# Relative cross-attention on one core: projections spread over four slots, exponentials ahead of a copy, reciprocals behind copies

## The chip, the cores and the metric

One Trainium2 chip, one of its cores. The metric is the device time of one execution in microseconds (us); shorter is better. One core has a matrix engine (PE; its weight loads are listed as PEld), a vector engine (DVE), a scalar engine (ACT), GpSimd (POOL) and a sync engine (SP), each with its own in-order instruction stream. Here SP and ACT also issue the DMAs of this stage.

## The reference

A decoder of two layers on x of shape (16, 112, 256), float32, with a context of shape (16, 375, 256). Each block is followed by residual and layer normalisation. Only the cross-attention of the second layer is touched:

```python
q = heads(x @ Wq)                          # 16 heads of 64
sim = (q @ k.T + q @ rel_k[dist]) * SCALE  # 77 text columns, dist = clip(j - i, -16, 16) + 16
out = softmax(sim) @ v + softmax(sim) @ rel_v[dist]
out += softmax(q @ k_image.T * SCALE) @ v_image * (tanh(alpha) + 1)   # 16 columns
out += softmax(q @ k_audio.T * SCALE) @ v_audio * (tanh(beta) + 1)    # 282 columns
x = layernorm(x + out @ Wo + bo)
```

Keys and values of the context were projected in an earlier stage and lie in DRAM.

## The kernel before

The program runs seven stages one after the other, and `cross_attention_relative` is the sixth (the feed-forward `ffn_binary` follows). It works on the 16 sequences b in turn, and on each in four **slots** (quads): a slot n = 4b + quad treats four heads. I call the slots of one sequence q0, q1, q2 and q3. Nothing is planned by a program: the order is written out by hand in one loop over n on each engine.

What a slot does for its four heads, and when:

- `scores(n, p)`, p = 0, 1: q times the keys, two heads each, into the PSUM banks `ps_s`. Pair p may be overwritten once `exponentials(n - 1, p)` is done.
- `row_max(n, p)` on DVE: adds the relative scores `skew` and takes the negated maxima. It needs `skew_loaded`.
- `exponentials(n, p)` on ACT: six activations with row sums.
- `invert(n, p)` on DVE: reciprocals of the sums. `normalise(n, p)` on POOL multiplies the probabilities by them.
- `turn_band(n)` on SP: after `normalise`, writes the text probabilities to DRAM (`scratch_spread`), waits for that write, and reads them back skewed as the 31 columns of the relative band. The read-back sets `band_loaded`.
- Three slots later (`T_LAG`): `turn_probs(n - 3)` transposes the probabilities on PE. It waits for `band_loaded` of slot n - 3. `take_turned` on DVE copies each transposed head out of PSUM.
- Four slots later (`AV_LAG`): `weigh_values(n - 4)` on PE and `take_out(n - 4)` on ACT.

Work for a whole sequence is hung on some of the slots: `project_x(b + 1)` in q0, `project_q(b + 1, 0)` and `(b + 1, 1)` (32 matmuls) both in q1, `relative_keys(b + 1, half)` in q2 and q3 with `take_rel` on ACT, and `project_out(b - 2)` (16 matmuls) at the end of q0, with `add_residual(b - 2)` on DVE behind it and `norm.apply(b - 2)` in q1. All these, and the transposes, share three PSUM banks `ps_r` in the order of the list `uses`; `begin(u)` waits until the use three places earlier has been copied out.

SP's queue is in order too. Its loop is

```python
for n in range(QUADS):
    b, quad = n // NQ, n % NQ
    if b + 1 < B and quad >= 2:
        turn_rel(b + 1, quad - 2)
    if n >= 1:
        turn_band(n - 1)
```

`turn_rel(b + 1, half)` waits for two `take_rel` copies, writes them to DRAM (`scratch_rel`), waits for the write, and starts the skewed load of `skew`, for which it does not wait. ACT's queue carries the loads of keys and values, behind the exponentials of each slot: keys in every slot, values in q0 (two), q1 (one) and q2 (three).

Of the kernel before, what the change touches and what calls it, by code (L numbers as in the profile page):

```python
# [1985 lines left out]
def cross_attention_relative(nc, shared, name, weights, store):  # L1986
# [23 lines left out]
    with ExitStack() as ctx:  # L2010
# [39 lines left out]
        for n in range(QUADS + AV_LAG):  # L2050
            b, quad = n // NQ, n % NQ
            if b + 1 < B and quad >= 2:
                uses += [("rel", b + 1, 2 * quad - 4), ("rel", b + 1, 2 * quad - 3)]
            if T_LAG <= n < QUADS + T_LAG:
                uses += [("turn", n - T_LAG, h) for h in range(4)]
            if b + 1 < B and quad == 0:
                uses += [("x", b + 1, 0)]
            if b + 1 < B and quad == 1:
                uses += [("q", b + 1, 0), ("q", b + 1, 1)]
            if b >= 2 and quad == 0:  # L2060
                uses += [("out", b - 2, 0)]
        uses += [("out", B - 1, 0)]
        place = {u: i for i, u in enumerate(uses)}
        by_act = [u[0] in ("x", "q", "rel") for u in uses]
        rank = [sum(by_act[:i + 1]) if by_act[i] else i + 1 - sum(by_act[:i + 1]) for i in range(len(uses))]
# [10 lines left out]
        def bank(u):  # L2076

            return ps_r[place[u] % BANKS]
# [46 lines left out]
        @block.tensor  # L2125
        def _(pe):
            def begin(u):

                i = place[u]
                if i >= BANKS:  # L2130
                    wait_taken(pe, uses[i - BANKS])
                return ps_r[i % BANKS]

            def project_x(b):
                u = ("x", b, 0)
                out = begin(u)
                for c in range(EC):
                    last = nc.tensor.transpose(out[:, c * S:(c + 1) * S], x[:, b, c * P:(c + 1) * P], ident[:S, :S])
                last.then_inc(raw, 1)

            def project_q(b, j):
                u = ("q", b, j)
                if j == 0:
                    wait_taken(pe, ("x", b, 0))
                out = begin(u)
                for m in range(4):
                    for c in range(EC):
                        at = (4 * j + m) * P
                        last = nc.tensor.matmul(out[:, m * S:(m + 1) * S], w_q[:, c, at:at + P], xT[:, c, :],
                                                start=(c == 0), stop=(c == EC - 1))  # L2150
                last.then_inc(raw, 1)

            def relative_keys(b, half):
                us = [("rel", b, 2 * half + odd) for odd in range(2)]
                for j in range(2):
                    wait_taken(pe, ("q", b, j))
                outs = [begin(u) for u in us]
                for i in range(4):
                    for odd in range(2):
                        rows = slice(odd * DH, odd * DH + DH)  # L2160
                        last = nc.tensor.matmul(outs[odd][:S, i * WIDE:(i + 1) * WIDE], q[rows, b % 2, 4 * half + i, :],
                                                rel_wide[rows, :], start=True, stop=True, tile_position=(odd * DH, 0))
                        if i == 3:
                            last.then_inc(raw, 1)

            def scores(n, p):
                b, m, u = n // NQ, n % NQ * 2 + p, 2 * n + p
                if p == 0:
                    pe.wait_ge(k_loaded[b % 2][n % NQ], 16 * (b // 2 + 1))
                if u >= 2:  # L2170
                    pe.wait_ge(exps_done, u - 1)
                for odd in range(2):
                    rows = slice(odd * DH, odd * DH + DH)
                    last = nc.tensor.matmul(ps_s[:S, 2 * p + odd, 0:CTX], q[rows, b % 2, m, :], kT[rows, b % 2, m, :],  # L2174
                                            start=True, stop=True, tile_position=(odd * DH, 0))
                last.then_inc(scores_raw, 1)

            def turn_probs(n):
                pe.wait_ge(low_ready, n + 1)
                pe.wait_ge(band_loaded[n % PROBS], 16 * (n // PROBS + 1))  # L2180
                for h in range(4):
                    out = begin(("turn", n, h))
                    for t, (at, width) in enumerate(CHUNKS):
                        last = nc.tensor.transpose(out[:width, t * S:(t + 1) * S], probs[:, n % PROBS, h, at:at + width],  # L2184
                                                   ident[:S, :S])
                    last.then_inc(raw, 1)

            def weigh_values(n):
                b = n // NQ
                wait_taken(pe, ("turn", n, 3))  # L2190
                if n % NQ == 0:
                    pe.wait_ge(v_loaded[b % 2], 16 * 6 * (b // 2 + 1))
                if n == 0:
                    pe.wait_ge(rel_v_placed, 32)
                if n >= 1:
                    pe.wait_ge(out_taken, n)
                for p in range(2):
                    at = p * S
                    for t, (_, width) in enumerate(CHUNKS):
                        for odd in range(2):  # L2200
                            row, h = odd * DH, n % NQ * 4 + 2 * p + odd
                            last = nc.tensor.matmul(ps_o[row:row + DH, at:at + S], v[:width, b % 2, t, h * DH:(h + 1) * DH],  # L2202
                                                    probsT[:width, n % TURNED, 2 * p + odd, t, :], start=(t == 0),
                                                    stop=(t == NCH - 1), tile_position=(0, row), skip_group_check=True)
                last.then_inc(av_done, 1)

            def project_out(b):
                pe.wait_ge(out_taken, NQ * (b + 1))
                out = begin(("out", b, 0))
                for m in range(NP):  # L2210
                    last = nc.tensor.matmul(out[:S, 0:E], outT[:, b % 2, m, :], w_o[:, m, :], start=(m == 0),
                                            stop=(m == NP - 1))
                last.then_inc(raw, 1)

            pe.wait_ge(zeroed, 1)
            project_x(0)
            project_q(0, 0)
            project_q(0, 1)
            pe.wait_ge(rel_k_ready, 1)
            for half in range(2):  # L2220
                relative_keys(0, half)
            for n in range(QUADS + AV_LAG):
                b, quad = n // NQ, n % NQ
                if n < QUADS:
                    scores(n, 0)
                    scores(n, 1)
                if b + 1 < B and quad >= 2:
                    relative_keys(b + 1, quad - 2)
                if n >= AV_LAG:
                    weigh_values(n - AV_LAG)  # L2230
                if T_LAG <= n < QUADS + T_LAG:
                    turn_probs(n - T_LAG)
                if b + 1 < B and quad == 0:
                    project_x(b + 1)
                if b + 1 < B and quad == 1:
                    project_q(b + 1, 0)
                    project_q(b + 1, 1)
                if b >= 2 and quad == 0:
                    project_out(b - 2)
            project_out(B - 1)  # L2240

        @block.scalar
        def _(act):
# [77 lines left out]
                load_v(0, piece)  # L2321
            for n in range(QUADS + AV_LAG):
                b, quad = n // NQ, n % NQ
                if b + 1 < B and quad >= 2:
                    take_rel(b + 1, 2 * quad - 4)
                    take_rel(b + 1, 2 * quad - 3)
                if n < QUADS:
                    exponentials(n, 0)
                    exponentials(n, 1)
                if n >= AV_LAG:  # L2330
                    take_out(n - AV_LAG)
# [8 lines left out]
                    load_k(b + 1, quad)  # L2340
                if b + 1 < B and quad == 0:
                    take_x(b + 1)
                if b + 1 < B and quad == 1:
                    take_q(b + 1, 0)
                    take_q(b + 1, 1)

        @block.vector
        def _(dve):
# [61 lines left out]
            for n in range(QUADS + AV_LAG):  # L2410
                b, quad = n // NQ, n % NQ
                if n < QUADS:
                    row_max(n, 0)
                    row_max(n, 1)
                if b >= 2 and quad == 1:
                    norm.apply(nc, dve, b - 2)
                if 2 <= n < QUADS + 2:
                    sum_low(n - 2)
# [1 line left out]
                if turning:  # L2420
                    take_turned(n - T_LAG, 0)
                    take_turned(n - T_LAG, 1)
                if n < QUADS:
                    invert(n, 0)
                if turning:
                    take_turned(n - T_LAG, 2)
                    take_turned(n - T_LAG, 3)
                if n < QUADS:
                    invert(n, 1)
                if b >= 2 and quad == 0:  # L2430
                    add_residual(b - 2)
            add_residual(B - 1)
            norm.apply(nc, dve, B - 1)

# [372 lines left out]
```

## Time and profile before

| | us |
|---|---|
| median of 3 runs (2110.12 to 2115.92) | 2114.16 |
| the profiled execution | 2124.72 |
| its span in the trace | 2122.9 |
| the touched stage in it, from the first scores to the last normalisation | about 1384 to 1980 |
| mean granted clock of PE over the span | 0.953 |

How to read it: the profile records one execution, 10.6 us longer than the median of the runs; 1.8 us of its time lie outside the span. A timeline row has start, duration, engine, line, operation, tiles and, in brackets, the idle time before it and what ended it.
### The profile page before, as it was taken

The page shows a single profiled execution, that of the slowest core. Times are in us where ns is not written, and L with a number is a line of the kernel's source. Part 1 is how long each engine was busy: PE and PEld are TensorE (multiplying, and loading weights), DVE is VectorE, ACT ScalarE, POOL GpSimd, SP SyncE. Part 2 cuts the span into 40 slices and gives each one's busy share as a digit, 9 for nine tenths or more (in the row PEclk, how much of TensorE's full clock was granted, in tenths as well). Part 3 has the DMA queues.
Part 4 walks back from the last instruction along what each step waited for, and adds up shares of the span by engine and source line. Part 5 has one row for each costly group of instructions (what it writes and reads, how often), then busy time and mean ns, then how long its engine had stood idle before and what let it go on. Part 6 is the DMA issues. An engine that isn't in the chain of part 4 may idle for free. (4 is left out here: it accounts for less than half of the span.)

```text
span 2122.9 us, 47800 instructions
## 1 busy us (share of the span) xinstructions
PE 1831.7 (86%) x15940; PEld 1432.8 (67%) x15940; DVE 1351.0 (64%) x5260; ACT 1028.2 (48%) x3514; POOL 788.0 (37%) x1329
## 2 busy tenths in 40 slices
PE   3999999999848888885886999858888988888698
PEld 3677777767625555655886999746676767666687
DVE  2888898888734555544776566546667666767322
ACT  1555555555403444444332556456656565655243
POOL 2344443434321111100111333246656666666022
PEclk9999999999878999997998999879999999999799
DMA  8522323322224222210000000155757665664200
GB/s 237 198 103 78 135 82 127 107 90 91 83 78 123 73 64 70 62 25 1 2 2 1 1 2 2 35 133 140 163 132 167 143 157 140 157 145 112 85 16 18
DMA packets 215728, 190.14 MB, mean 90 GB/s; under 512 B 148300, under 2 KB 190108, under 8 KB 215484
## 3 DMA queue, kind: packets, MB, share of 16 engines
q1 hardware_dynamic: 192764, 136.08, 23.2%
q10 hardware_dynamic: 22720, 51.00, 9.5%
q8 instruction: 128, 2.10, 0.4%
q14 instruction: 116, 0.95, 0.1%
HBM read 94.42 MB, written 76.28 MB: 80 GB/s over the span
## 5 line engine op out<-in xcount | busy, mean ns | idle before, releaser
L2444 POOL TENSOR_SCALAR l1xa_probs<-l1xa_probs,l1xa_inverse,l1xa_gain 112x282 f32<-112x282 f32 (+2 forms) x768 | 338.3, 458 | 214.5 <-DVE l1xa_inverse L2371 214.5
L2297 ACT ACTIVATE l1xa_probs<-l1xa_ps_s,l1xa_neg_max 112x282 f32<-112x282 f32 (+1 forms) x512 | 192.7, 390 | 0.0
L1560 DVE TENSOR_REDUCE l0xa_less_old<-l0xa_ps_r 112x2 f32<-112x750 f32 x128 | 114.3, 936 | 122.1 <-PE l0xa_ps_r L1380 122.0
L1053 DVE MATCH_REPLACE8 l0sa_left<-l0sa_top,l0sa_left 112x112 f32<-112x112 f32 x768 | 190.4, 259 | 0.2 <-issue 0.2
L2184 PE MATMUL l1xa_ps_r<-all_ident,l1xa_probs 112*96 112x112 f32 (+2 forms) x1024 | 134.2, 280 | 38.6 <-issue 23.2
L2378 DVE COPY l1xa_probsT<-l1xa_ps_r 128x448 f32<-128x448 f32 x256 | 145.9, 610 | 27.2 <-PE l1xa_ps_r L2184 26.1
L1051 DVE MAX8 l0sa_top<-l0sa_left 112x8 f32<-112x112 f32 x768 | 153.0, 261 | 0.0
L1102 POOL TENSOR_SCALAR l0sa_taken<-l0sa_left 112x448 f32<-112x448 f32 x64 | 85.2, 1331 | 179.4 <-DVE l0sa_left L1053 149.1
L2297 ACT ACTIVATE l1xa_probs<-l1xa_text,l1xa_neg_max 112x77 f32<-112x77 f32 x256 | 93.9, 367 | 116.2 <-DVE l1xa_neg_max L2363 116.2
L2174 PE MATMUL l1xa_ps_s<-l1xa_kT,l1xa_q 64*112 64x375 f32 x512 | 108.5, 521 | 47.8 <-ACT l1xa_probs L2297 47.8
L2184 PEld LDWEIGHTS l1xa_ps_r<-all_ident,l1xa_probs 112*96 112x96 f32 (+2 forms) x1024 | 109.0, 158 | 59.9 <-issue 26.1
L890 PE MATMUL l0sa_ps_c<-l0sa_audio,ctxp_w_k_audio 128*128 128x282 f32 x512 | 141.5, 408 | 2.0 <-ACT l0sa_values L1009 2.0
L898 PE MATMUL l0sa_ps_c<-ctxp_w_v_audio,l0sa_audio 128*126 128x512 f32 (+1 forms) x288 | 137.0, 600 | 0.0
L1515 ACT ACTIVATE l0xa_probsT<-l0xa_ps_r 125x672 f32<-125x672 f32 x128 | 86.5, 728 | 93.3 <-PE l0xa_ps_r L1393 90.1
L2202 PEld LDWEIGHTS l1xa_ps_o<-l1xa_probsT,l1xa_v 96*64 96x64 f32 (+2 forms) x2048 | 100.8, 138 | 25.3 <-issue 17.2
L2202 PE MATMUL l1xa_ps_o<-l1xa_probsT,l1xa_v 96*64 96x112 f32 (+2 forms) x2048 | 114.8, 265 | 3.1 <-DVE l1xa_probsT L2378 1.7
L1009 ACT COPY l0sa_values<-l0sa_ps_c 126x512 f32<-126x512 f32 (+4 forms) x100 | 58.4, 584 | 111.5 <-PE l0sa_ps_c L898 100.6
L1642 POOL TENSOR_TENSOR l0xa_kT<-l0xa_k_cos,l0xa_k_sin 128x750 f32<-128x750 f32 x16 | 28.4, 1778 | 224.5 <-DVE l0xa_k_sin L1588 224.5
L2297 ACT ACTIVATION_READ_ACCUMULATOR l1xa_probs<-l1xa_ps_s,l1xa_neg_max 112x1 f32 x512 | 109.3, 213 | 0.0
L2360 DVE TENSOR_REDUCE l1xa_neg_max<-l1xa_ps_s 112x2 f32<-112x564 f32 (+1 forms) x256 | 106.7, 459 | 0.0
L890 PEld LDWEIGHTS l0sa_ps_c<-l0sa_audio,ctxp_w_k_audio 128*128 128x128 f32 x512 | 90.9, 191 | 19.2 <-ACT l0sa_values L1009 2.9
L2174 PEld LDWEIGHTS l1xa_ps_s<-l1xa_kT,l1xa_q 64*112 64x112 f32 x512 | 38.7, 175 | 89.3 <-ACT l1xa_probs L2297 51.4
(261 smaller groups left out, 4386.0 us busy)
## 6 DMA issues: line engine op xcount, KB each, us to landing
scratch_k<-l0sa_keys SPq DMA_DIRECT2D x32, 750.0 KB, 4.2
l1xa_kT<-scratch_k ACTq DMA_DIRECT2D x64, 375.0 KB, 4.9
scratch_v_audio<-l0sa_values SPq DMA_DIRECT2D x32, 504.0 KB
scratch_rel<-l1xa_rel SPq DMA_DIRECT2D x32, 444.5 KB, 4.5
l1xa_v<-scratch_v_audio ACTq DMA_DIRECT2D x32, 384.0 KB
l1xa_skew<-scratch_rel SPq DMA_DIRECT2D x32, 269.5 KB, 5.1
scratch_spread<-l1xa_probs SPq DMA_DIRECT2D x64, 134.8 KB, 4.9
l0xa_context<-in_ctxT SPq DMA_DIRECT2D x16, 375.0 KB, 3.7
```

The lines of the kernel that those rows point to most:

```text
L890: last = nc.tensor.matmul(out[:, 0:AUD], keys_of["w_k_audio"][:, c, i * P:(i + 1) * P], audio[:, g % 2, c, j * AUD:(j + 1) * AUD], start=( ...
L898: last = nc.tensor.matmul(out[:rows, :], source[:, c, lo:lo + rows], wide[:, c, j * 512:(j + 1) * 512], start=(c == 0), stop=(c == EC - 1))
L1051: ins = nc.vector.max(top8[:, n % 2, i, r, :], source[:, n % 2, i, :])
L1053: ins = nc.vector.match_replace(left[:, n % 2, i, :], top8[:, n % 2, i, r, :], source[:, n % 2, i, :], TAKEN)
L1560: nc.vector.tensor_reduce(less_old[:, b % 2, first:first + NQ + 1:NQ], banks(("query", n, half))[:S, :, 0:CTX], AX_X, ALU.max, negate=True ...
L2174: last = nc.tensor.matmul(ps_s[:S, 2 * p + odd, 0:CTX], q[rows, b % 2, m, :], kT[rows, b % 2, m, :], start=True, stop=True, tile_position= ...
L2184: last = nc.tensor.transpose(out[:width, t * S:(t + 1) * S], probs[:, n % PROBS, h, at:at + width], ident[:S, :S])
L2202: last = nc.tensor.matmul(ps_o[row:row + DH, at:at + S], v[:width, b % 2, t, h * DH:(h + 1) * DH], probsT[:width, n % TURNED, 2 * p + odd, ...
L2297: last = nc.scalar.activation(probs[:, n % PROBS, h, to:end], sources[j], ACT.Exp, bias=neg_max[:, n % 2, j, h:h + 1], accum_out=total[:, ...
L2360: nc.vector.tensor_reduce(neg_max[:, n % 2, j, 2 * p:2 * p + 2], here[:, :, lo:hi], AX_X, ALU.max, negate=True)
L2378: nc.vector.tensor_copy(probsT[:, n % TURNED, h].rearrange("p t s -> p (t s)"), bank(("turn", n, h))[:, 0:NCH * S]).then_inc(taken_dve, 1)
L2444: last = nc.gpsimd.tensor_scalar(at, at, inverse[:, n % 2, j, h:h + 1], gain[:, j:j + 1], ALU.mult, ALU.mult)
```

## The change

It does four things. `project_q` is split: half 0 stays in q1 and half 1 goes to q2, on PE and on ACT. `project_out` is split into two halves of eight matmuls that accumulate into one bank: the first at the end of q3 of the following sequence, the second in q0 after that, now directly behind the scores; `add_residual` follows it at once, and `norm.apply` goes from q1 to q3, two slots later. On ACT, `exponentials(n, 0)` goes ahead of the two `take_rel`. On DVE, both `invert` go behind all four `take_turned`. The loads of keys and values and SP's order are as before.

```diff
-            if b + 1 < B and quad == 1:
-                uses += [("q", b + 1, 0), ("q", b + 1, 1)]
-            if b >= 2 and quad == 0:
-                uses += [("out", b - 2, 0)]
-        uses += [("out", B - 1, 0)]
+            if b + 1 < B and 1 <= quad <= 2:
+                uses += [("q", b + 1, quad - 1)]
+            if b >= 1 and quad == 3:
+                uses += [("out", b - 1, 0)]
...
             def relative_keys(b, half):
                 us = [("rel", b, 2 * half + odd) for odd in range(2)]
-                for j in range(2):
-                    wait_taken(pe, ("q", b, j))
+                wait_taken(pe, ("q", b, half))
...
-            def project_out(b):
-                pe.wait_ge(out_taken, NQ * (b + 1))
-                out = begin(("out", b, 0))
-                for m in range(NP):
+            def project_out(b, half):
+                pe.wait_ge(out_taken, NQ * b + 2 * half + 2)
+                out = begin(("out", b, 0)) if half == 0 else bank(("out", b, 0))
+                for m in range(4 * half, 4 * half + 4):
                     last = nc.tensor.matmul(out[:S, 0:E], outT[:, b % 2, m, :], w_o[:, m, :], start=(m == 0),
-                                            stop=(m == NP - 1))
-                last.then_inc(raw, 1)
+                                            stop=(m == NP - 1), skip_group_check=True)
+                if half == 1:
+                    last.then_inc(raw, 1)
...
                 if n < QUADS:
                     scores(n, 0)
                     scores(n, 1)
+                if b >= 2 and quad == 0:
+                    project_out(b - 2, 1)
...
-                if b + 1 < B and quad == 1:
-                    project_q(b + 1, 0)
-                    project_q(b + 1, 1)
-                if b >= 2 and quad == 0:
-                    project_out(b - 2)
-            project_out(B - 1)
+                if b + 1 < B and 1 <= quad <= 2:
+                    project_q(b + 1, quad - 1)
+                if b >= 1 and quad == 3:
+                    project_out(b - 1, 0)
+            project_out(B - 1, 1)
...
+                if n < QUADS:
+                    exponentials(n, 0)
                 if b + 1 < B and quad >= 2:
                     take_rel(b + 1, 2 * quad - 4)
                     take_rel(b + 1, 2 * quad - 3)
                 if n < QUADS:
-                    exponentials(n, 0)
                     exponentials(n, 1)
...
-                if b + 1 < B and quad == 1:
-                    take_q(b + 1, 0)
-                    take_q(b + 1, 1)
+                if b + 1 < B and 1 <= quad <= 2:
+                    take_q(b + 1, quad - 1)
...
-                if b >= 2 and quad == 1:
+                if b >= 2 and quad == 0:
+                    add_residual(b - 2)
+                if b >= 2 and quad == 3:
                     norm.apply(nc, dve, b - 2)
...
                     take_turned(n - T_LAG, 0)
                     take_turned(n - T_LAG, 1)
-                if n < QUADS:
-                    invert(n, 0)
-                if turning:
                     take_turned(n - T_LAG, 2)
                     take_turned(n - T_LAG, 3)
                 if n < QUADS:
+                    invert(n, 0)
                     invert(n, 1)
-                if b >= 2 and quad == 0:
-                    add_residual(b - 2)
```

## Rows read from the trace of the kernel before

**Rows 1.** The page's head: the span.

```profile
span 2122.9 us, 47800 instructions
```

**Rows 2.** Stretches of the stage: us, busy of each engine, PEclk, DMA share, GB/s.

```profile
1437.00:1444.00 7.00, 6.96 (x48) 6.79 (x48) 2.47 (x6) 1.35 (x6) 4.85 (x12) 0.76 0.53 138
...
1440.00:1948.00 508.00, 443.05 (x4392) 345.14 (x4391) 352.57 (x985) 319.22 (x1544) 326.66 (x738) 0.99 0.64 149
```

**Rows 3.** Timeline of PE: a slow q1, then q0 to q2 of a later round.

```profile
1437.04 2.45 PE L2184 MATMUL l1xa_ps_r<-all_ident,l1xa_probs 112*125 112x112 f32 x16 [2.92 <-issue]
1439.28 4.82 PE L2149 MATMUL l1xa_ps_r<-l1xa_xT,l1xa_w_q 128*128 128x112 f32 x32
1444.02 1.52 PE L2174 MATMUL l1xa_ps_s<-l1xa_kT,l1xa_q 64*112 64x375 f32 x8
...
1678.30 3.68 PE L2211 MATMUL l1xa_ps_r<-l1xa_w_o,l1xa_outT 128*112 128x256 f32 x16 [0.28 <-DVE l1xa_probsT L2378]
1681.91 1.52 PE L2174 MATMUL l1xa_ps_s<-l1xa_kT,l1xa_q 64*112 64x375 f32 x8
...
1686.53 1.99 PE L2184 MATMUL l1xa_ps_r<-all_ident,l1xa_probs 112*125 112x112 f32 x16 [1.41 <-issue]
1688.49 3.80 PE L2149 MATMUL l1xa_ps_r<-l1xa_xT,l1xa_w_q 128*128 128x112 f32 x32
1692.22 1.52 PE L2174 MATMUL l1xa_ps_s<-l1xa_kT,l1xa_q 64*112 64x375 f32 x8
...
1696.23 2.02 PE L2184 MATMUL l1xa_ps_r<-all_ident,l1xa_probs 112*125 112x112 f32 x16
```

**Rows 4.** Timeline of SP's DMA queue: first issue, one round, last issue.

```profile
1412.72 0.30 SPq L2095 DMA_DIRECT2D scratch_rel<-l1xa_rel  x1
...
1661.11 0.30 SPq L2095 DMA_DIRECT2D scratch_rel<-l1xa_rel  x1
...
1665.83 0.57 SPq L2104 DMA_DIRECT2D scratch_spread<-l1xa_probs  x1
1673.45 0.30 SPq L2108 DMA_DIRECT2D l1xa_probs<-scratch_spread  x1
...
1679.01 0.57 SPq L2104 DMA_DIRECT2D scratch_spread<-l1xa_probs  x1
1684.59 0.30 SPq L2108 DMA_DIRECT2D l1xa_probs<-scratch_spread  x1
...
1695.76 0.30 SPq L2095 DMA_DIRECT2D scratch_rel<-l1xa_rel  x1
...
1909.71 0.30 SPq L2095 DMA_DIRECT2D scratch_rel<-l1xa_rel  x1
```

**Rows 5.** Line 2104, the band's write to DRAM: issue to landing.

```profile
DMA to landing us min/median/max: 2.8/5.0/9.1
```

**Rows 6.** Timeline of ACT and its queue in q2 of that round.

```profile
1694.63 1.07 ACT L2281 COPY l1xa_rel<-l1xa_ps_r 112x508 f32<-112x508 f32 x2 [1.77 <-PE l1xa_ps_r L2161]
1695.59 0.37 ACT L2297 ACTIVATE l1xa_probs<-l1xa_text,l1xa_neg_max 112x77 f32<-112x77 f32 x1
...
1697.72 0.38 ACT L2297 ACTIVATE l1xa_probs<-l1xa_text,l1xa_neg_max 112x77 f32<-112x77 f32 x1
...
1698.12 0.31 ACTq L2261 DMA_DIRECT2D l1xa_v<-scratch_v_audio  x1
```

**Rows 7.** Timeline of DVE: copies of q1, first maxima of q2.

```profile
1688.36 1.11 DVE L2378 COPY l1xa_probsT<-l1xa_ps_r 128x448 f32<-128x448 f32 x2
...
1694.14 0.30 DVE L2363 TENSOR_REDUCE l1xa_neg_max<-l1xa_text 112x2 f32<-112x154 f32 x1
```

**Rows 8.** Timeline of PE at the end of the stage.

```profile
1948.93 2.17 PE L2202 MATMUL l1xa_ps_o<-l1xa_probsT,l1xa_v 125*64 125x112 f32 x32 [1.46 <-ACT l1xa_outT L2307]
...
1962.28 0.65 PE L2184 MATMUL l1xa_ps_r<-all_ident,l1xa_probs 112*125 112x112 f32 x4 [1.69 <-DVE l1xa_probsT L2378]
...
1973.50 3.71 PE L2211 MATMUL l1xa_ps_r<-l1xa_w_o,l1xa_outT 128*112 128x256 f32 x16 [0.55 <-ACT l1xa_outT L2307]
```

## The prediction

> **What bounds the kernel now.** The span is 2122.9 us [rows 1]; only the stage from 1384 to 1980 is touched. I looked first at the share of busy time by stretch. In the steady part PE is busy 443 of 508 us, 87%, DVE 353, ACT 319, POOL 327 [rows 2]. That reads like a kernel near PE's limit whose gaps an even spread of projections could fill. The timeline says otherwise, so I read the waits ahead of the projections next.
>
> In q1 PE stands 1.41 us before the transposes although nothing on PE or DVE is missing [rows 3]. The queue of SP explains it. SP issued the read-back of q2's band at 1684.59 [rows 4], and PE starts at 1686.53, 1.94 us later: the transposes wait for `band_loaded`. Why was that read so late? SP has been working without a pause since 1661.11: relative write, band write (issued 1665.83, read back 1673.45), second relative write, band write (1679.01), read back 1684.59. Each write is waited for, and the next begins behind it. That is 23.48 us of transfers in a row, called the **chain** below.
>
> The chain begins when `take_rel` of q2 is done, and `take_rel` comes from PE's work behind the chain's end. So it closes into a **ring**:
>
> - chain: 1661.11 to 1684.59, 23.48
> - landing of the read-back: 1.94, to 1686.53
> - PE, transposes to the scores of q2: 1.96 + 3.73 = 5.69, to 1692.22
> - q2's scores to the next relative write: 3.54, to 1695.76
>
> Sum 34.65, exactly from one relative write to the next [rows 3, 4]. There are 15 such writes; the first is at 1412.72 and the last at 1909.71, so the mean of 14 rounds is 35.50. The 0.85 over the round shown is what the chain varies, DVE copies that come late, and PE's clock (below). PE's idle time is therefore a result of the ring and no room to be filled.
>
> **The change, part by part.**
>
> *`project_q` split.* Only half 0 is left between the transposes of q1 and the scores of q2: 3.73 / 2 = 1.87 instead of 3.73, so PE's part of the ring is 1.96 + 1.87 = 3.83, **-1.86**. Half 1 goes to q2, behind q2's `relative_keys`, which now needs half 0 alone.
>
> *`exponentials(n, 0)` ahead of `take_rel`.* This lengthens the ring. `take_rel` used to start 2.41 after q2's scores (1694.63 against 1692.22). Now ACT first waits for the maxima, which end 2.22 after the scores (1694.14 + 0.30) [rows 7], then runs six activations, 1695.59 to 1697.72 = 2.13 [rows 6], then the two copies, 1.07, and 0.06 to the issue: 2.22 + 2.13 + 1.07 + 0.06 = 5.48 instead of 3.54, **+1.94**. What is queued behind: SP's relative write and with it the whole chain; and on PE the second and third transposed head of q2 and q3, whose PSUM banks these copies free. The first copy ends about 4.9 after the scores and the second 5.4, while PE wants the banks at 4.01 + 0.5 = 4.5 and 5.0 [rows 3]: 0.4 to 0.7 us of new waiting in each of q2 and q3. PE has that time, next paragraph.
>
> *Where PE's time goes.* From the scores of q2: q2 lasts 4.01 + 1.96 + 1.87 = 7.8, q3 4.01 + 1.96 + 1.8 (half of 3.61, the spacing of `project_out`, 1678.30 to 1681.91) = 7.8, both before the new wait (1.2 for the two). q0 is 3.2 (scores and values, 1681.91 to 1685.12) + 1.8 + 1.96 + 0.5 for `project_x` and its bank = 7.5, and q1's transposes are due 3.2 later: 7.8 + 7.8 + 1.2 + 7.5 + 3.2 = 27.5. The band lands at 5.48 + 23.48 + 1.94 = 30.9. So all of PE's waiting gathers in one place, about **3.4 us before the transposes of q1**, where 1.41 stood. A round of PE alone would be 27.5 + 3.83 = 31.3.
>
> *Splitting `project_out`, residual and normalisation.* 3.61 us leave the end of q0. In the steady part they cost nothing before or after where the ring binds; their cover is the 3.4 us above, and without it they count as the 31.3. DVE's residual (about 1.2) comes before q0's copies rather than before q1's maxima, under the same cover. The band of q1, which could hold q0, lands earlier than PE asks for it: 5.48 + (1673.45 - 1661.11 = 12.34) + 1.94 = 19.8 against 7.8 + 7.8 + 1.2 + 5.0 = 21.8.
>
> *Reciprocals behind the copies.* POOL starts later by two copies, 1.1 us [rows 7]. The probabilities that it makes are wanted by SP's band write, which waits its turn in the chain several us longer; if that cover were gone the price would be 1.1 per slot. Taken at nothing.
>
> *The loads.* Unmoved in their queue, but the chain moves against them. The first of q2's four loads is issued 5.9 after its scores (1698.12 against 1692.22) [rows 6], and they stay there, as the exponentials of q2 end where they ended (5.48 + 2.13 = 7.6 against 7.7). The relative write goes from 3.54 to 5.48 and so falls among them; the band write behind it, which took 7.6 as it stood in them (1665.83 to 1673.45) and takes 2.8 at best [rows 5], then comes later. The relative write took 4.4. Bounds: it stays at 4.4 and the band write falls to 5.0, -2.6; or it waits for nearly all loads, +4.0, and the band write, still behind the load of `skew`, falls only to the 5.6 of q2's (1679.01 to 1684.59), +2.0. I take **0**: the same bytes go through the same engines, only in another order. The Trainium skill says in "DMA: Bandwidth & Descriptors", section "Queues, rings and completion order", that each DMA engine takes turns between the queues that have work for it, a packet at a time. By that rule the relative write gets turns at once beside the loads and would be stretched by less than twice its own 4.4, as an estimate +2 to +3, which the band write about gives back; no row here shows that pair together.
>
> *Clock.* After a 2.92 us wait the transposes and q took 6.98 us (1437.04 to 1444.02) at a mean clock of 0.76, against 5.69 at full clock [rows 2, 3]: +1.29. Before, few rounds waited so long; now each waits 3.4. What lies on the ring is transposes, half of q and the first scores. Half of the slow q is 2.37 instead of 1.87, and the transposes lose 0.28: 0.8; at most the whole 1.3; nothing if the clock holds. I take **0.9** per round, and 0.2 for what else varies.
>
> *The end of the stage.* There no ring binds. Half of `project_out(B - 2)` fits into the 1.46 us wait, the late copies of DVE behind the normalisation (1.69) come on time, and the 0.55 before the last projection is filled [rows 8]. 1.46 + 1.69 + 0.55 = 3.7, with some more behind it: **-4**; bounds 0 and -5.
>
> **Sum.** Ring: 23.48 + 1.94 + 3.83 + 5.48 = 34.73; with 0.9 + 0.2 it is 35.83 against 35.50: 14 x 0.33 = +4.6. With -4 it comes to +0.6: the profiled execution goes from 2124.7 to about 2125.3, and less the 10.6 by which it stands over the median, **2115 us**.
>
> **The rivals.**
>
> 1. *The chain gets shorter* (faster). The band write leaves the loads, and the relative write is not held up by them: -2.6, ring 32.1, nearly PE's 31.3; with 0.55 of variation 14 x (32.7 - 35.5) = -39, with -4: 2071. For it: 7.6 against 2.8 us of the same transfer [rows 4, 5]. Against it: the relative write then lies in the loads itself. Half of it gives 2093.
> 2. *The relative write is held up* (slower). It moves 1.94 us later, to the loads' issue, and waits for them; +2.0 per round, 14 x 2.0 = +28: 2143. It decides from +0.5 per round on. For it: the band write's 7.6 among these very loads. Against it: it would be issued 0.4 ahead of the first.
> 3. *The clock drops for more than the ring's stretch* (slower). The wait of 3.4 us stands in every round and PE starts each q1 at 1.2 GHz; the ring loses 1.3 and late copies and scores another 0.4: 14 x 0.6 = +8 more: 2123. For it: the row at 0.76. Against it: the steady part as a whole held 0.99. "TensorE: Matmul & The Clock Gate" of the Trainium skill, section "HAM oscillation — how this bites in real kernels", describes this case, a kernel in which every turn of the loop begins cold after its DMA wait.
>
> **How the numbers follow.** My forecast, ring unchanged in length, has 0.48, and its own range is 2103 to 2127 (chain by 0.8 us either way, clock between 0 and 1.3). Rival 1 has 0.17, rival 2 0.17, rival 3 0.18. The measurement tells about 0.3%, 6 us, from no change. Faster than 2108: most of rival 1 and 0.18 of the forecast, 0.34. Within: 0.22 of the forecast, 0.01 of rival 1, 0.02 of rival 2, 0.06 of rival 3: 0.31. Slower: 0.35. The range, 2092 to 2142, leaves out the full size of rivals 1 and 2.
>
> **What would show it.** Right: SP's chain without a pause as before, about 23.5 from relative write to the second read-back; the transposes of q1 starting 2 us behind that read-back, after a wait of 3 us or more; q2's relative write about 5.5 after its scores; short waits inside the transposes of q2 and q3; no wait for the band in q0; a lower clock behind q1's wait. Wrong: a chain shorter or longer by over 1 us, or q1's transposes that wait for something else. It would also fall if DVE, with the residual now in q0, made q1's scores late by more than the 3.4 us in hand.

## The result and the profile after

The changed kernel takes 2079.38 us (median of 4, 2070.18 to 2084.96) against 2114.08: a ratio of 0.9853 with a 95% interval of 0.9831 to 0.9876. I had forecast 2115 with a range of 2092 to 2142. It is **1.5% faster**, outside the range on the side of rival 1. Timed again (experiment 9) it gave 0.9864, 0.9822 to 0.9906.

The profiled execution after took 2077.74 us. Its head, the answer to [rows 1], with the busy time of the engines:

```profile
span 2075.9 us, 47769 instructions
## 1 busy us (share of the span) xinstructions
PE 1821.2 (88%) x15940; PEld 1426.7 (69%) x15940; DVE 1359.0 (65%) x5260; ACT 1028.8 (50%) x3514; POOL 793.3 (38%) x1329
```

The span is 47.0 shorter. The queue of SP tells where most of it came from. One round of the changed kernel, to be laid beside [rows 4] (start, duration, then the DMA; L2094 is the relative write, L2103 the band write, L2107 its read-back):

```profile
1578.15 0.30 SPq L2094 DMA_DIRECT2D scratch_rel<-l1xa_rel  x1
1583.62 0.30 SPq L2098 DMA_DIRECT2D l1xa_skew<-scratch_rel  x1
1583.97 0.91 SPq L2103 DMA_DIRECT2D scratch_spread<-l1xa_probs  x1
1588.17 0.30 SPq L2107 DMA_DIRECT2D l1xa_probs<-scratch_spread  x1
...
1593.32 0.57 SPq L2103 DMA_DIRECT2D scratch_spread<-l1xa_probs  x1
1598.40 0.30 SPq L2107 DMA_DIRECT2D l1xa_probs<-scratch_spread  x1
...
1609.91 0.30 SPq L2094 DMA_DIRECT2D scratch_rel<-l1xa_rel  x1
```

The relative write takes 5.5 us (4.4 before), but the band write behind it 4.2 (7.6 before). The chain is 1598.40 - 1578.15 = 20.25 where it was 23.48, and the round 31.76 where it was 34.65. Line 2103 in this kernel from 1440 to 1860 us, to be laid beside [rows 5]:

```profile
DMA to landing us min/median/max: 2.9/4.2/6.2
```

PE in the same round, the answer to [rows 3]; the first row is the second half of `project_out`:

```profile
1590.82 1.98 PE L2209 MATMUL l1xa_ps_r<-l1xa_w_o,l1xa_outT 128*112 128x256 f32 x8
...
1600.46 1.99 PE L2182 MATMUL l1xa_ps_r<-all_ident,l1xa_probs 112*125 112x112 f32 x16 [0.59 <-issue]
1602.42 2.01 PE L2148 MATMUL l1xa_ps_r<-l1xa_xT,l1xa_w_q 128*128 128x112 f32 x16
1604.36 1.52 PE L2172 MATMUL l1xa_ps_s<-l1xa_kT,l1xa_q 64*112 64x375 f32 x8
...
1608.37 0.65 PE L2182 MATMUL l1xa_ps_r<-all_ident,l1xa_probs 112*125 112x112 f32 x4
1609.39 1.53 PE L2182 MATMUL l1xa_ps_r<-all_ident,l1xa_probs 112*125 112x112 f32 x12 [0.37 <-ACT l1xa_rel L2281]
```

The transposes of q1 still start when the band lands (1598.40 + 2.06 = 1600.46), but the wait is 0.59 and not 3.4; over the 13 rounds after the first it is 0.2 to 2.5, 1.3 in the mean, and in the first 7.0. The new wait for `take_rel` inside the transposes of q2 is there, 0.37. After its q, q2's scores come 1.94 later, and the relative write 5.55 after those, as forecast 5.48.

Where the 47.0 us of the span went:

| stretch | before | after | difference |
|---|---|---|---|
| start of the program to the first relative write of the loop | 1412.72 | 1408.82 | -3.9 |
| 14 rounds, relative write to relative write | 14 x 35.50 = 496.99 | 14 x 33.21 = 464.95 | -32.0 |
| last relative write to the next stage's first transposes | 72.20 | 63.79 | -8.4 |
| from there to the end | 141.0 | 138.3 | -2.7 |

Of these, -3.9 and -2.7 lie in work that the change does not touch. The profiled execution of before lay 10.6 us above the median (2124.72 against 2114), that of after near its own, which is why the span fell by 47 and the median by 35.

### The profile page after: what moved, and what is told of

The parts are those of the page before. It is cut to its first block and busy times, and to the rows that moved or that the text cites. A ratio compares the mean times of both kernels' runs of the same rounds, so it can differ in the third digit from the quotient of the medians.

```text
span 2075.9 us, 47769 instructions
## 1 busy us (share of the span) xinstructions
PE 1821.2 (88%) x15940; PEld 1426.7 (69%) x15940; DVE 1359.0 (65%) x5260; ACT 1028.8 (50%) x3514; POOL 793.3 (38%) x1329
## 5 line engine op out<-in xcount | busy, mean ns | idle before, releaser
L2442 POOL TENSOR_SCALAR l1xa_probs<-l1xa_probs,l1xa_inverse,l1xa_gain 112x282 f32<-112x282 f32 (+2 forms) x768 | 344.2, 465 | 183.2 <-DVE l1xa_inverse L2371 183.1
L2182 PE MATMUL l1xa_ps_r<-all_ident,l1xa_probs 112*96 112x112 f32 (+2 forms) x1024 | 138.9, 283 | 37.0 <-issue 13.0
L2378 DVE COPY l1xa_probsT<-l1xa_ps_r 128x448 f32<-128x448 f32 x256 | 145.6, 618 | 35.8 <-PE l1xa_ps_r L2182 32.6
L2172 PE MATMUL l1xa_ps_s<-l1xa_kT,l1xa_q 64*112 64x375 f32 x512 | 101.2, 510 | 16.7 <-ACT l1xa_probs L2297 16.7
L2200 PEld LDWEIGHTS l1xa_ps_o<-l1xa_probsT,l1xa_v 96*64 96x64 f32 (+2 forms) x2048 | 99.1, 136 | 22.1 <-issue 14.4
L2356 DVE TENSOR_TENSOR l1xa_text<-l1xa_ps_s,l1xa_skew 112x154 f32<-112x154 f32 x128 | 39.9, 311 | 93.7 <-PE l1xa_ps_s L2172 71.4
```

What stands on the lines that cost most here:

```text
L2378: nc.vector.tensor_copy(probsT[:, n % TURNED, h].rearrange("p t s -> p (t s)"), bank(("turn", n, h))[:, 0:NCH * S]).then_inc(taken_dve, 1)
L2442: last = nc.gpsimd.tensor_scalar(at, at, inverse[:, n % 2, j, h:h + 1], gain[:, j:j + 1], ALU.mult, ALU.mult)
```

## The experiments

Theory A, formed after the result: the chain got shorter because the relative write now stands among q2's loads and the band write behind it has escaped them. Theory B: the even spread of projections filled PE's gaps, and the chain is a by-product. Twelve runs, and three more for what was then open. All figures but the ratio come from one profile each, over the 13 rounds after the first: the relative write, the band write of q1, the chain, the rest (read-back of q2's band to the next relative write; in brackets its shortest) and the round. PEclk is the mean granted clock of PE from 1440 to 1860 us. The one execution that is profiled can lie up to 11 us from its kernel's median, so the ratio and the rounds need not agree to better than that.

| kernel | ratio to before (95%) | rel. write | band write | chain | rest | round | PEclk |
|---|---|---|---|---|---|---|---|
| before | 1 | 4.33 | 7.81 | 23.6 | 11.9 (11.2) | 35.5 | 0.98 |
| changed | 0.985 (0.983 to 0.988) | 5.64 | 4.26 | 20.5 | 12.5 (11.5) | 33.0 | 0.98 |
| 1 exponentials first | 1.006 (1.003 to 1.008) | 5.39 | 4.48 | 21.0 | 13.9 (13.1) | 35.0 | 0.99 |
| 2 q split | 0.989 (0.985 to 0.993) | 4.17 | 7.34 | 23.3 | 10.0 (9.4) | 33.3 | 1.00 |
| 3 one load out of q2 | 0.995 (0.993 to 0.997) | 4.08 | 5.02 | 21.8 | 12.4 (11.2) | 34.2 | 1.00 |
| 4 changed, copies first | 0.989 (0.984 to 0.994) | 4.15 | 7.21 | 22.4 | 10.5 (9.4) | 32.8 | 0.97 |
| 5 before, again | one run | 4.09 | 7.64 | 23.3 | 12.2 (11.2) | 35.5 | 0.98 |
| 6 out split | 1.021 (1.015 to 1.026) | 4.06 | 7.88 | 23.7 | 14.6 (11.3) | 38.3 | 0.91 |
| 7 changed, old reciprocals | 0.988 (0.983 to 0.993) | 5.64 | 4.32 | 21.4 | 12.9 (11.5) | 34.3 | 0.96 |
| 8 changed, copies first, one load out of q2 | 0.979 (0.974 to 0.984) | 4.69 | 4.66 | 20.9 | 12.1 (10.7) | 33.0 | 0.97 |
| 9 changed, again | 0.986 (0.982 to 0.991) | 5.82 | 4.41 | 21.1 | 12.2 (11.3) | 33.4 | 0.98 |
| 10 changed, one load more in q2 | 1.011 (1.007 to 1.014) | 6.04 | 5.65 | 23.0 | 14.0 (12.7) | 37.0 | 0.92 |
| 11 changed, one load out of q2 | 0.983 (0.980 to 0.987) | 5.18 | 3.73 | 20.2 | 12.7 (11.4) | 32.9 | 0.98 |
| 12 changed, copies first, loads a slot earlier | 0.984 (0.980 to 0.988) | 4.70 | 4.08 | 20.6 | 13.0 (10.7) | 33.6 | 0.96 |
| 13 q split, exponentials first | 0.994 (0.991 to 0.996) | 5.51 | 4.26 | 21.4 | 12.1 (11.4) | 33.5 | 1.00 |
| 14 q split, one load out of q2 | 0.989 (0.986 to 0.993) | 4.10 | 5.19 | 21.0 | 12.2 (10.0) | 33.2 | 1.00 |
| 15 as 8, again | 0.977 (0.972 to 0.981) | 4.53 | 4.52 | 19.9 | 12.2 (10.7) | 32.1 | 0.98 |

**1. Exponentials first, alone.** In the kernel before:

```diff
+                if n < QUADS:
+                    exponentials(n, 0)
                 if b + 1 < B and quad >= 2:
                     take_rel(b + 1, 2 * quad - 4)
                     take_rel(b + 1, 2 * quad - 3)
                 if n < QUADS:
-                    exponentials(n, 0)
                     exponentials(n, 1)
```

> The kernel before with one edit alone: exponentials(n, 0) ahead of the two take_rel. Theory A (transfers): the relative write now leaves at about 5.5 us after q2's scores, among the loads, and the band write behind it escapes them; it falls from 7.6 to about 4, the chain from 23.6 to about 20.3. Ring 20.3 + 1.94 + 5.69 + 5.48 = 33.4 against 34.7: about 14 x 1.5 = 20 us faster, near 2093. Theory B (PE's gaps filled by the even spread made the gain): nothing is spread here and the copy comes 1.9 us later, so no gain, 2114, or up to 27 us slower; a shorter chain would be a consequence of the spread and is not seen.

On the chain Theory A is right in direction and nearly in size: 21.0, where about 20.3 was expected and 23.6 stood. SP's queue in this kernel, a relative write, the band write behind it and its read-back:

```profile
1587.21 0.30 SPq L2095 DMA_DIRECT2D scratch_rel<-l1xa_rel  x1
...
1592.82 0.69 SPq L2104 DMA_DIRECT2D scratch_spread<-l1xa_probs  x1
1596.86 0.30 SPq L2108 DMA_DIRECT2D l1xa_probs<-scratch_spread  x1
```

The relative write takes 5.3 and the band write 4.0 with nothing spread, so the short chain is no by-product of PE's order. The shortest rest is 13.1, which is 1.94 + 5.69 + 5.48 of the prediction. The time is a miss for Theory A: 20 us faster was expected and 0.6% slower came, which lies within what Theory B had said of the time. The ring lost 2.6 of chain and gained 1.9. Its round of 35.0 looks better than the time because the profiled execution is the quickest of ten (2112.23, median 2117.64). Part of the rest shows in the first round, which was 38.2 us here; in the seven kernels with exponentials first it was 35.4 to 38.2, in ten profiles with copies first, nine were 30.3 to 34.9 and one 38.3. The mean granted clock over the whole program was also lower, 0.949 to 0.956 in its ten runs against 0.953 to 0.964 in the nineteen of the kernel before on the same chip. What causes either is open.

**2. q split, alone.** `project_q(b + 1, quad - 1)` for quad 1 and 2, likewise `take_q` and the list `uses`.

> The kernel before with project_q split over q1 and q2 alone (PE, ACT and the order of banks). Theory A: the relative write leaves 3.5 us after q2's scores as before, so the chain stays near 23.5 with a band write of 7 to 8; the ring loses only half of q, 1.86: about 26 us faster at most, near 2088. Theory B: half of PE's unevenness is gone, 10 to 20 us faster, whatever the chain does.

```profile
1569.77 0.30 SPq L2095 DMA_DIRECT2D scratch_rel<-l1xa_rel  x1
...
1574.04 0.57 SPq L2104 DMA_DIRECT2D scratch_spread<-l1xa_probs  x1
1581.40 0.30 SPq L2108 DMA_DIRECT2D l1xa_probs<-scratch_spread  x1
```

SP's queue again: the band write is back at 7.4, the chain at 23.3, and the shortest rest is 9.4, where 1.94 + 3.83 + 3.54 = 9.3. Both figures are as Theory A had them, and 24 us were gained.

**3. One load of values from q2 to q1, alone.** No engine's work moves.

```diff
                 if 1 <= b < B and quad == 1:
                     load_v(b, 1)
+                    load_v(b, 2)
                 if 1 <= b < B and quad == 2:
-                    load_v(b, 2)
                     load_v(b, 3)
```

> The kernel before with one load of values (384 KB) issued in q1 and no longer in q2; no work of PE, DVE, ACT or POOL moves. Theory A: the band write of q1 stands behind 384 KB less and falls from 7.6 to about 5.5; the chain falls by about 2 and the time by 14 x 2 = 28 at most, 2086 to 2100. Theory B: PE's order is untouched, so 2114 within 6 us.

The band write falls by 2.8, the second pair of writes rises by 1.2 in sum, the chain falls by 1.8, and the kernel is 0.5% faster. No engine's work moved, so this is the effect of a transfer's place alone.

**4. The changed kernel with copies first.** The edit of 1, backwards.

> The changed kernel with the two take_rel ahead of exponentials(n, 0) again. Theory A: the relative write leaves at 3.5 again, the band write stands in the loads and takes over 7 again, chain near 23.5; ring 23.5 + 1.94 + 3.83 + 3.54 = 32.8, against some 32.2 of the changed kernel in its steady rounds: 0 to 10 us slower than the changed kernel, 2080 to 2090. Theory B: PE's spread is whole, so the gain stays and the chain stays short, near 20.

The band write is at 7.2 again with PE's spread whole: Theory B's short chain is refuted. The round hardly changes, since 2 us of chain are paid by 2 us of rest.

**5. The kernel before, again.**

> The kernel before, unedited, profiled once more, to see how much of a difference between two profiles is the execution and not the kernel. If the chain of transfers is set by order and by the loads alone, it comes out at 23.5 within 0.3, and any difference in time goes with PE's granted clock and with stretches outside the stage: 2097 to 2117.

2115.16 us; chain 23.3 against 23.6, round the same 35.5. The chain is the kernel's and not the execution's.

**6. `project_out` split, alone,** with residual and normalisation moved as in the change.

> The kernel before with project_out split over q3 and q0 alone, residual and normalisation moved with it. Ring theory: nothing of project_out lies on the ring (relative write to relative write through q1's transposes), chain and fixed part stay at 23.5 and 11.2; only rounds in which q0 was held up and the end of the stage gain: 0 to 12 us faster. Spread theory: a quarter of PE's unevenness leaves q0, 10 to 20 us faster.

Both expectations missed: it is 2.1% **slower**. PE from q1's scores on, at the same place as [rows 3], the read-back of q2's band on SP's queue with the two loads of q1 on ACT's, and the stretch from 1440 to 1860 (us, busy of PE, PEld, DVE, ACT, POOL, PEclk, DMA share, GB/s):

```profile
1574.46 1.77 PE L2201 MATMUL l1xa_ps_o<-l1xa_probsT,l1xa_v 125*64 125x112 f32 x32
1582.08 3.38 PE L2183 MATMUL l1xa_ps_r<-all_ident,l1xa_probs 112*125 112x112 f32 x16 [5.86 <-issue]
1585.26 4.08 PE L2148 MATMUL l1xa_ps_r<-l1xa_xT,l1xa_w_q 128*128 128x112 f32 x32
1589.27 1.52 PE L2173 MATMUL l1xa_ps_s<-l1xa_kT,l1xa_q 64*112 64x375 f32 x8
```

```profile
1577.73 0.31 SPq L2107 DMA_DIRECT2D l1xa_probs<-scratch_spread  x1
...
1577.78 0.33 ACTq L2263 DMA_DIRECT2D l1xa_v<-scratch_v_audio  x1
...
1578.15 0.45 ACTq L2250 DMA_DIRECT2D l1xa_kT<-scratch_k  x1
```

```profile
1440.00:1860.00 420.00, 354.27 (x3410) 284.99 (x3407) 273.07 (x754) 247.20 (x1186) 250.36 (x561) 0.91 0.59 141
```

The chain is untouched, 23.7. With 3.6 us of `project_out` gone from the end of q0, PE comes to q1's transposes early and waits 5.86 us in one piece. The rest rises from 11.9 to 14.6 in the mean, and the rows give it two parts of like size.

The first is the read-back itself. Here q1 begins earlier against the chain, so its two loads (384 and 375 KB) are issued with the read-back, and PE starts 4.35 us behind it, not 1.94. In this one kernel the transposes start 3.5 to 4.9 us behind the read-back in the nine rounds where the loads were issued before it or less than 0.1 us after, and 2.0 to 2.1 in the four where they came 0.3 to 0.9 later. The mean is 3.6, and 2.1 in the kernel before.

The second is PE's clock. After the wait the transposes take 3.38 instead of 1.99, at a granted clock of 0.50 from 1582.00 to 1585.30: PE has fallen to its lower level of 1.2 GHz. Transposes and q, which lie on the ring, take 7.2 us here and 7.5 in the mean, against 5.69 at full clock and 6.25 in the mean before; twelve of the 13 rounds are slow. This is rival 3, and larger than I had priced it. "TensorE: Matmul & The Clock Gate" of the Trainium skill, section "HAM oscillation — how this bites in real kernels", says that a kernel which waits for a DMA in every turn of its loop begins each turn cold; the trace agrees, with 0.91 against 0.98.

**7. The changed kernel with the old place of the first reciprocal.**

> The changed kernel with the first reciprocal back between the copies. Taken at nothing in the prediction: same as the changed kernel within 0.3%, chain 20.5. If POOL's earlier start mattered for the band write, the chain would be shorter and the time lower by up to 1.1 us in each round, 15 us.

0.988 against 0.985 and 0.986, with overlapping intervals: no difference that these runs tell, as taken in the prediction. Its profile, the slowest of four executions, has a longer chain and round than the changed kernel's, with one wait of 6.4 us in it; one profile does not tell whether the edit did that.

**8. Copies first and one load out of q2, in the changed kernel.** The edits of 3 and 4 together.

> The changed kernel with the two take_rel ahead of exponentials(n, 0) as before, and the third load of values in q1 rather than q2: the relative write leaves at 3.5, ahead of the loads, and the band write meets less of them. Transfer theory: relative write 4.1, band write about 5, chain about 21.5, ring 21.5 + 1.94 + 3.83 + 3.54 = 30.8, about PE's own round of 30.1 plus its clock: rounds of 31.5 to 32, 10 to 20 us under the changed kernel and the one with copies first, 2060 to 2070. If PE's round already binds the changed kernel, it stays within 5 us of it.

0.979, and 0.977 when repeated as 15: the best kernel here.

**9 to 12, on one chip.**

> The changed kernel, unedited, timed and profiled once more on the chip of the three runs beside it: 0.983 to 0.988 of the kernel before, chain 20.5 within 0.5.

The baseline, 2086.11 us; the chain, 21.1, lies just outside the 0.5 expected around 20.5.

> The changed kernel with 384 KB more in q2: the load of values of q1 is issued in q2 (v 1, 2, 3 and the keys, some 1.5 MB). No work of an engine moves. Transfer theory: the relative write and the band write stand in these loads, the chain goes from 20.5 to 22 or 23; the ring is then 33.5 to 34.5, PE waits 2 us or more before q1's transposes and part of its clock is lost: 15 to 40 us slower than the changed kernel. PE theory (the even spread sets the time): within 6 us of it.

The edit: `load_v(b, 1)` moves from q1 to q2. SP's queue, the read-back of q2's band and the writes of the next round, then PE in q1 and q2:

```profile
1571.00 0.30 SPq L2107 DMA_DIRECT2D l1xa_probs<-scratch_spread  x1
...
1583.78 0.30 SPq L2094 DMA_DIRECT2D scratch_rel<-l1xa_rel  x1
...
1589.97 1.52 SPq L2103 DMA_DIRECT2D scratch_spread<-l1xa_probs  x1
1596.38 0.30 SPq L2107 DMA_DIRECT2D l1xa_probs<-scratch_spread  x1
```

```profile
1573.09 3.01 PE L2182 MATMUL l1xa_ps_r<-all_ident,l1xa_probs 112*125 112x112 f32 x16 [1.97 <-DVE l1xa_probs L2386]
1575.89 2.44 PE L2148 MATMUL l1xa_ps_r<-l1xa_xT,l1xa_w_q 128*128 128x112 f32 x16
1578.26 1.52 PE L2172 MATMUL l1xa_ps_s<-l1xa_kT,l1xa_q 64*112 64x375 f32 x8
```

384 KB more in q2, no instruction of an engine moved, and 50 us of difference: from 2086 to 2136, slower than the kernel before. The chain of 23.0 is nearly the length that I had taken for the changed kernel, and I infer that this is about what it would have been then. The band landed late (1571.00 + 2.09 = 1573.09), and the transposes behind the wait took 3.01 and half of q 2.44, at a clock of 0.92 over the stretch. (The releaser named, L2386 of DVE, ended at 1572.33, 0.8 before the transposes start; the 2.09 us behind the read-back fit the band.) Eight waits of this kernel between 1440 and 1860 us are longer than 3 us. I had expected 15 to 40.

> The changed kernel with 384 KB less in q2 (third load of values issued in q1). Transfer theory: relative write from 5.6 to below 5, chain to about 19.5, ring 30.8, under PE's own round of 31.3: the waits of PE before q1's transposes nearly vanish, 5 to 15 us faster than the changed kernel. PE theory: within 6 us of it.

The chain falls by 1 as expected, the time by 4 us, with overlapping intervals, where 5 to 15 were expected: that is within the 6 us that the other theory allowed. PE's own round is near.

> The changed kernel with the take_rel copies first again and the loads of values a slot earlier: first piece in q3 of the sequence before, second in q0, third and fourth in q1, so q2 loads keys alone. Transfer theory: relative write 4.1, band write of q1 near 4, the second relative write and band write a little longer under q3's and q0's loads; chain 20 or less, ring 29.5, PE's round of about 30.5 binds: 2055 to 2068, at or below the kernel with one load moved (0.979). If the bytes only change place within the chain, the chain stays above 21 and the time at 0.979 or above.

In the mean the chain is 20.6, but it alternates between 18.3 and 23.5 in the middle of the stage. In three rounds with a long one (22.2 to 23.5) the read-back is issued among q1's loads, which are four issues here, PE starts 4.6 to 5.4 us behind it after a wait of 6.2 to 8.2 us, and a slow spell follows. 0.984: not the gain expected. Taking loads out of q2 put them on another link of the same ring.

**13 to 15, on one chip.** What the split of `project_out` is worth.

> The kernel before with project_q split and exponentials(n, 0) first, that is the changed kernel without the split of project_out, without the moved normalisation and with the old reciprocals. Ring theory: chain 20.5 to 21, fixed part 11.25, ring 32, project_out whole at the end of q0 fills the place where PE would wait: as fast as the changed kernel (0.985) or up to 10 us faster, and PE's clock at 1.00. If the split of project_out is worth something once the chain is short, this one is 5 to 15 us slower than the changed kernel.

> The kernel before with project_q split and one load of values moved from q2 to q1, nothing else. Ring theory: chain 21.7 as with that load moved alone, fixed part 9.3 as with q split alone: ring 31.0, PE's clock at 1.00 as in both of these; rounds of 31.5 to 32.5, 2060 to 2075, at or under the best so far (0.979). If the gains do not add because DVE's late copies bind first, 2080, as with q split alone.

> The fastest version so far (changed kernel, copies first, one load of values in q1), again, on the chip of the other two: 0.974 to 0.984 of the kernel before.

13 is the changed kernel without the split of `project_out` and what goes with it, 0.994, some 15 to 17 us slower against its own baseline than the changed kernel, at or just over the end of the 5 to 15 that I had named for a split that is worth something. 14 has q split and one load out of q2, and none of the rest: 0.989, and not the 2060 to 2075 of the ring. 15, with the split, has 0.977. In ten of 13 rounds 13 takes 33.2 to 33.4 and 14 takes 32.8 to 33.1, with chains from 17.9 to 23.7 in 14, at a clock of 1.00. Something else binds. PE and DVE in q1 of 14:

```profile
1635.95 1.44 PE L2183 MATMUL l1xa_ps_r<-all_ident,l1xa_probs 112*125 112x112 f32 x12
1638.41 0.65 PE L2183 MATMUL l1xa_ps_r<-all_ident,l1xa_probs 112*125 112x112 f32 x4 [1.02 <-DVE l1xa_probsT L2375]
```

```profile
1632.91 0.42 DVE L2391 TENSOR_TENSOR l1xa_z<-l1xa_ps_r,l1xa_x_bias 112x256 f32<-112x256 f32 x1 [3.23 <-PE l1xa_ps_r L2210]
...
1636.41 0.40 DVE L139 TENSOR_SCALAR all_x<-l1xa_z,l1xa_mean_var,l1xa_rstd 112x256 f32<-112x256 f32 x1
1636.73 0.47 DVE L2380 TENSOR_TENSOR l1xa_low_part<-l1xa_probs,l1xa_low 112x308 f32<-112x308 f32 x1
...
1637.75 1.14 DVE L2375 COPY l1xa_probsT<-l1xa_ps_r 128x448 f32<-128x448 f32 x2
```

DVE waits 3.23 us for the whole `project_out`, then does residual, maxima and normalisation ahead of the copies, and the fourth head's transposes wait 1.02 for them. This **second bound of 33 us** is what the split of `project_out` with the moved residual removes. While the ring was at 35 it was hidden, so the split could only gather the wait. With the ring short the split is worth 31.6 us (2086.71 against 2055.06, 14 against 15, the copies' order being the same in both). Not all of it is this bound. The two profiles differ by 29.3 us of span: 14.4 in the 13 rounds, where PE's waits from 1440 to 1860 us fall from 34.0 to 15.4 us; 6.6 in the first round, which in 14 was the slow one of 38.3; 7.8 behind the last relative write; 0.5 ahead of the loop. 15 has the moved normalisation and the new place of the reciprocals too, which go with the split, so that figure is for the group; experiment 7 gave the reciprocals no difference that could be told.

## Why the prediction was wrong

*The ring* was right for the kernel before. SP's transfers in a row, closed through q1's transposes and `take_rel`, set its round: the shortest rest came out as added up in six kernels (before, 1, 2, 4, 6 and the changed one: 11.2, 13.1, 9.4, 9.4, 11.3, 11.5 against 11.2, 13.1, 9.3, 9.3, 11.2, 11.25). In 8, 10, 12, 14 and 15 even the shortest rest is 0.7 to 1.5 above its sum, so there something else takes part.

*q split, -1.86, and exponentials first, +1.94*: right to 0.1 (experiments 2 and 1). The relative write came 5.55 after q2's scores, the wait for `take_rel` in q2 was 0.37.

*The loads, taken at 0*: **the step that failed.** The chain fell by 3.1 (23.6 to 20.5): relative write +1.3, band write -3.5, the second pair together -0.9. My argument, the same bytes through the same engines in another order, does not hold for transfers that are waited for one after the other. The two writes of q1's part took 12.1 us in sum before and 9.9 after. I infer that the loads now run while SP would wait for the relative write anyway; the runs show the sum, not the inside. The estimate of the prediction from the Trainium skill, "DMA: Bandwidth & Descriptors", section "Queues, rings and completion order", +2 to +3 on the relative write, was also too high against 1.3. My bound of -2.6 was not wide enough, because the second pair was not in it. In time the shorter chain little more than paid for the +1.94 that came with it: with copies first again the changed kernel has 0.989 beside 0.985 and 0.986, with overlapping intervals (experiments 4 and 9), and the q split alone gave 24 us (experiment 2).

*PE's wait of 3.4 us* before q1's transposes did not appear (1.3 in the mean), as it was the difference of chain and PE's round. PE's own round, 31.3 by my sum, is about what the quickest rounds show, 31.6 to 31.8; the mean, 33.0, stayed 1.7 above.

*Clock, 0.9 per round*: in the changed kernel transposes and half of q took 4.45 in the mean against 3.83 at full clock, +0.6; before, the two and all of q took 6.25 against 5.69, so that almost as much had been paid already. Where long waits came in most rounds, the price was mis-sized: 1.9 in 10 (5.76 against 3.83) and 1.8 in 6 (7.48 against 5.69). I had allowed 0.9, and 1.3 at most. Experiment 10, with a chain of 23.0, was 1.1% slower than the kernel before; I infer that at 23.5 the changed kernel would have been some 20 us slower too, and not the same.

*The landing of the read-back, 1.94*: taken as fixed, and it is not. From read-back to transposes it was 2.6 in the mean in the changed kernel and 3.6 in 6, where q1's loads are issued with it.

*The end of the stage, -4*: 8.4 in this pair of profiles.

*`project_out` at nothing in the steady part*: the split left the chain alone, but it was not free. By itself it gathered PE's wait and moved q1's loads under the read-back, +2.8 per round (experiment 6). Nor did I look for the bound under the ring: in 14 against 15 the split is worth 1.1 per round. Against the changed kernel, 13 without it has 0.994 for 0.985 and 0.986, so more than half of the gain goes with the split; but there the profiles put the difference at the end of the stage. Behind the last relative write 13 takes 211.3 us, 9 takes 205.0 and the changed kernel 202.1, while the 14 rounds take 471.7 in 13 and 471.8 in 9.

*The sum by measured terms*: chain 20.5, read-back to transposes 2.6, transposes and half of q 4.45, scores to the next write 5.5, 33.0 per round over the 13 rounds instead of 35.8. With the first round the mean is 33.2: 14 x (33.2 - 35.5) = -32, with -8.4 at the end about -40, against -35 in the medians. It is rival 1, to which I gave 0.17 and a price of 2071. Its doubt, that the relative write itself would lie in the loads, cost 1.3 us and not 2 to 4.

## What to carry to other kernels

Where one queue issues transfers and waits for each, add them up over a round: busy shares hide such a ring (87% on PE here), and PE's gaps are then its result. When a change shifts such a chain in time, price every transfer in it against the other queue's loads in both places; do not argue that bytes are conserved. And before spreading work that stands in front of a wait, ask what the wait becomes and which loads move under the transfer that is waited for: the same edit was 2% slower while the ring was long and, reciprocals moved with it, some 1.5% faster once it was short.

## What the runs showed of the hardware that was not expected

One 384 KB load, moved by one slot on ScalarE's queue, was worth 50 us of 2086 (experiments 9 and 10), through two steps: 1.9 us more of chain, and 1.7 us more behind it in each round, 1.5 of that in transposes and half of q (5.76 against 4.29), at a clock of 0.92 against 0.98.

PE starts 2.0 to 2.1 us behind a read-back of 54 KB when the next loads of the other queue come 0.3 us or more after it, and 3.5 to 4.9 us behind it when two loads, of 384 and 375 KB, are issued with it or up to 1.4 us ahead (experiment 6).

A single wait of 5.86 us on PE was followed by transposes at 3.38 us where 1.99 is normal. The size of the pieces went with the clock more than their sum did. From 1440 to 1860 us PE waited 52 us in 10, eight times for over 3 us, at 0.92; it waited 55 and 56 us in the kernel before (its profile and experiment 5), never for over 2.5 us, at 0.98. With 34 to 48 us in pieces of at most 1.7 the clock was 1.00 (experiments 2, 3, 13 and 14).
